# Combining gathers beside the last nodes, a row table of 37 tiles, six row buffers

## The diff under test

The table keeps the results of the first 37 tiles (NKEEP); those of the other 19 (NLATE) stay in SBUF and are added by scatters. So the places can be worked out before the last node blocks: five batches of `locate` of nine (12 columns each, seven of 14 before) run in and around node blocks 46 to 48, and 14 of the 49 combines are placed there and before the late tiles' loop. Six combine buffers stand in place of four. In the loop SyncE asks for the rows of tile s + 3 ahead of the combines' stores, where it asked for those of tile s + 2 in the same turn. On GpSimd, scatters of the last node rows are placed between groups of gathers. The rest of the diff is views, semaphores and the split of one loop step.

```diff
+NKEEP = NSEL - 4
+NLATE = PAIRS - NKEEP
+YZ = NKEEP * 2 * P
 FAR = 1048576.0
-LB = 14
-NB = 4
+LB = 12
+BATCHES = -(-2 * NT // LB)
+COMBS = ((1, 3), (2, 3), (3, 2))
+NB = 6
...
-        def node(n, s=None, j=None, e=None):
+        def node(n, s=None, j=None, e=None, combs=(0, 0)):
 
             last = isinstance(n, int) and n == FULL
             if not last:
@@ -517,15 +527,41 @@
                 tile_w1(s)
             if not last:
                 x_load(n + 1)
+            comb_io(combs[0])
             node_store(n)
             if s is not None:
                 tile_rows(s)
             if j is not None:
                 tile_w2(j)
-                if not_first(j):
+                if not_first(j) and not (isinstance(j, int) and j > NKEEP):
                     y_store(j - 1)
+            comb_io(combs[1])
             if e is not None:
                 expert_store(e)
+
+        def comb_load(t):
+
+            rows, b = rows_of(t), t % NB
+            if t >= NB:
+                sp.wait_ge(s_cst[b], CS0[b] + 16 * (t // NB))
+            sp.wait_ge(s_out, 16 * t + 32)
+            sp.dma_start(comb[b][0:rows, 2, :], out[t * P:t * P + rows, :]).then_inc(s_cxl[b], 16)
+
+        def comb_store(t):
+
+            rows, b = rows_of(t), t % NB
+            sp.wait_ge(s_cd, t + 1)
+            sp.dma_start(out[t * P:t * P + rows, :], comb[b][0:rows, 2, :]).then_inc(s_cst[b], 16)
+
+        def comb_io(count):
+
+            for t in range(done_io[0], min(done_io[0] + count, NT)):
+                comb_store(t)
+                if t + NB - 1 < NT:
+                    comb_load(t + NB - 1)
+            done_io[0] += count
+
+        done_io = [0]
...
-        for n in range(FULL - 1, NT):
-            node(n, s=n - SEL0, j=n - SEL0 - 1)
+        n = FULL - 2
+        node(n, s=n - SEL0, j=n - SEL0 - 1)
+        for t in range(NB - 1):
+            comb_load(t)
+        node(FULL - 1, s=NSEL - 2, j=NSEL - 3, combs=COMBS[0])
+        node(FULL, s=NSEL - 1, j=NSEL - 2, combs=COMBS[1])
         tile_w2(NSEL - 1)
-        y_store(NSEL - 2)
+        comb_io(COMBS[2][0])
...
-        y_store(NSEL - 1)
+        comb_io(COMBS[2][1])
...
+        tile_rows(NSEL + 2, 1)
+
         for k in range(NPOST):
             s = NSEL + k
             if s + 2 < PAIRS:
-                tile_rows(s + 2, s % 2)
                 e = tile_w1(s + 2, s % 2)
-            for c in range(3):
-                comb_io(4 * k + c)
+            if s + 3 < PAIRS:
+                tile_rows(s + 3, (s + 1) % 2)
+            comb_io(3)
             if s + 2 < PAIRS:
                 tile_w2(s + 2, s % 2, e)
-            comb_io(4 * k + 3)
+            comb_io(1)
...
+        def combine(count):
+
+            for t in range(done_g[0], min(done_g[0] + count, NT)):
+                rows, b = rows_of(t), t % NB
+                pool.wait_ge(s_place, t // (LB // 2) + 1)
+                if t >= NB:
+                    pool.wait_ge(s_cd, t - NB + 1)
+                for k in range(2):
+                    pool.indirect_dma_start(out=comb[b][0:rows, k, :], out_offset=None, in_=ytab[:, :],
+                                            in_offset=bass.IndirectOffsetOnAxis(ap=idxc[0:rows, 2 * t + k:2 * t + k + 1], axis=0)
+                                            ).then_inc(s_cg[b], 16)
+            done_g[0] += count
+
+        done_g = [0]
+        t = EIT - CTX_IT - 3
+        scatters(t)
+        pool.wait_ge(s_ys, 32 + 16 * NKEEP)
+        combine(2)
+        scatters(t + 1)
+        combine(8)
+        scatters(t + 2)
+        combine(6)
+        scatters(FULL)
         for k in range(2):
             pool.wait_ge(s_sc[k], 16 * NT + 16)
-
-        pool.wait_ge(s_list, 2)
-        pool.wait_ge(s_ys, 32 + 16 * NSEL)
-        for t in range(NT):
-            rows, b = rows_of(t), t % NB
-            pool.wait_ge(s_list, 2 + t // (LB // 2))
-            if t >= NB:
-                pool.wait_ge(s_cst[b], CS0[b] + 16 * (t // NB))
-            for k in range(2):
-                pool.indirect_dma_start(out=comb[0:rows, b, k, :], out_offset=None, in_=ytab[:, :],
-                                        in_offset=bass.IndirectOffsetOnAxis(ap=idxc[0:rows, 2 * t + k:2 * t + k + 1], axis=0)
-                                        ).then_inc(s_cg[b], 16)
+        combine(NT)
 
         for b in range(NB):
             pool.wait_ge(s_cst[b], CS0[b] + 16 * -(-(NT - b) // NB))
-        for k in range(NPOST):
-            pool.wait_ge(s_yg, NSEL + k + 2)
+        for k in range(NLATE):
+            pool.wait_ge(s_yg, NKEEP + k + 2)
             if k:
-                pool.wait_ge(s_add, 32 * k)
+                pool.wait_ge(s_add, AD0 + 32 * k)
             for a in range(2):
                 pool.indirect_dma_start(out=out[:, :], out_offset=bass.IndirectOffsetOnAxis(ap=toki[:, k, a:a + 1], axis=0),
                                         in_=late[k][:, a, :], in_offset=None, compute_op=ALU.add).then_inc(s_add, 16)
-        pool.wait_ge(s_add, 32 * NPOST)
...
+        def locate(b):
+
+            cols = min(LB, 2 * NT - b * LB)
+            at = slice(b * LB, b * LB + cols)
+            shape = [P, cols, 2 * NKEEP]
+            where = located[:, 0:cols * 2 * NKEEP].rearrange("p (t s) -> p t s", t=cols)
+            lim, far = (t[:, :, :].rearrange("p k s -> p (k s)").unsqueeze(1).to_broadcast(shape) for t in (limit, shift))
+            lch(dve.tensor_tensor(where, slotall[:, at].unsqueeze(2).to_broadcast(shape), lim, ALU.is_ge))
+            lch(dve.tensor_tensor(where, where, far, ALU.mult))
+            lch(dve.reduce_sum(placed[:, at], where, axis=X))
+            lch(dve.scalar_tensor_tensor(out=placed[:, at], in0=placed[:, at], scalar=FAR, in1=slotall[:, at],
+                                         op0=ALU.add, op1=ALU.add))
+            dve.tensor_scalar(idxc[:, at], placed[:, at], float(YZ), None, op0=ALU.min).then_inc(s_place, 1)
+
+        def comb_add(count):
+
+            for t in range(done_c[0], min(done_c[0] + count, NT)):
+                r, b = slice(0, rows_of(t)), t % NB
+                dve.wait_ge(s_cg[b], CG0 + 32 * (t // NB + 1))
+                lch(dve.tensor_tensor(comb[b][r, 0, :], comb[b][r, 0, :], comb[b][r, 1, :], ALU.add))
+                dve.wait_ge(s_cxl[b], CX0 + 16 * (t // NB + 1))
+                dve.tensor_tensor(comb[b][r, 2, :], comb[b][r, 2, :], comb[b][r, 0, :], ALU.add).then_inc(s_cd, 1)
+            done_c[0] += count
+
+        done_c = [0]
...
+            if batch is not None:
+                locate(batch)
+                comb_add(combs[0])
...
+        limits()
+        node(EIT - 1, n, n - 1, s=n - SEL0, j=n - SEL0 - 1)
+        locate(0)
+        locate(1)
+        node(None, FULL - 1, FULL - 2, s=NSEL - 2, j=NSEL - 3, batch=2, combs=COMBS[0])
+        node(None, FULL, FULL - 1, s=NSEL - 1, j=NSEL - 2, batch=3, combs=COMBS[1])
...
+        locate(4)
+        comb_add(COMBS[2][0])
         tile_y(j, 0, j + 1, banks[5])
+        for b in range(5, BATCHES):
+            locate(b)
+        comb_add(COMBS[2][1])
```

More of the change, by code:

```diff
@@ L52 @@
 ZROW = NEXP * CAP
-YZ = NSEL * 2 * P
+NKEEP = NSEL - 4
+NLATE = PAIRS - NKEEP
+YZ = NKEEP * 2 * P
 FAR = 1048576.0
-LB = 14
-NB = 4
+LB = 12
+BATCHES = -(-2 * NT // LB)
+COMBS = ((1, 3), (2, 3), (3, 2))
+NB = 6
 def program(nc, x, src, dst, edge_weight, gnn_W1, gnn_b1, gnn_W2, gnn_b2, Wqkv, Wout, gamma,
@@ L153, in whole @@
     ident16 = sb("ident16", [P, P], F16)
-    wkvh, wkvl = (sb(n, [P, KC, 2 * D], F16) for n in ("wkvh", "wkvl"))
+    wkv = sb("wkv", [P, 2, KC, 2 * D], F16)
+    wkvh, wkvl = wkv[:, 0, :, :], wkv[:, 1, :, :]
     iota8 = sb("iota8", [P, NEXP])
@@ L232, in whole @@
     gates = dabT[:, 600:600 + 2 * PAIRS].rearrange("p (s a) -> p s a", a=2)
-    toki = dabT[:, 328:328 + 2 * NPOST].bitcast(I32).rearrange("p (s k) -> p s k", k=2)
+    toki = dabT[:, 320:320 + 2 * NLATE].bitcast(I32).rearrange("p (s k) -> p s k", k=2)
     idxc = dabT[:, 360:360 + 2 * NT].bitcast(I32)
     slotall = dabT[:, 460:460 + 2 * NT]
-    shift = wallT[:, 0:2 * NSEL].rearrange("p (k s) -> p k s", k=2)
+    shift = wallT[:, 0:2 * NKEEP].rearrange("p (k s) -> p k s", k=2)
     placed = wallT[:, 100:100 + 2 * NT]
-    limit = dabT[:, 720:720 + 2 * NSEL].rearrange("p (k s) -> p k s", k=2)
+    limit = dabT[:, 720:720 + 2 * NKEEP].rearrange("p (k s) -> p k s", k=2)
     g64 = dabT[:, 560:576].rearrange("p (c e) -> p c e", c=KC)
@@ L257, in whole @@
     xlp = acc_flat[:, 8704:9216].bitcast(F16).rearrange("p (h c n) -> p h c n", h=2, c=KC)
-    located = wqkv[:, :, :].rearrange("p c n -> p (c n)")[:, 0:LB * 2 * NSEL].rearrange("p (t s) -> p t s", t=LB)
-    comb = acc_flat[:, 9216:9216 + NB * 3 * D].rearrange("p (b k d) -> p b k d", b=NB, k=3)
+    located = wkv[:, :, :, :].rearrange("p a c n -> p (a c n)").bitcast(F32)
+    comb = [acc_flat[:, 9216 + b * 3 * D:9216 + (b + 1) * 3 * D].rearrange("p (k d) -> p k d", k=3) for b in range(4)]
+    comb += [view[:, 0:3 * D].rearrange("p (k d) -> p k d", k=3)
```

(120 more changed lines are left out.)

## The computation

```python
xn = _layernorm(x)
x = x + gnn(xn, src, dst, edge_weight, ...) + attention(xn[None], ...)[0]
# mixture of experts on layernorm(x), top 2 of 8:
logits = xt @ Wr + br
top_p, top_idx = jax.lax.top_k(softmax(logits), 2)
weights = top_p / top_p.sum(axis=-1, keepdims=True)
h = gelu(einsum('end,edh->enh', xe, W1) + b1[:, None, :])   # H = 1024
y = einsum('enh,ehd->end', h, W2) + b2[:, None, :]
out = (weights[:, :, None] * sel).sum(axis=1)               # sel: y of the two experts
x = x + out
```

## Baseline

| what | value |
|---|---|
| time, median of 3 (range) | 1940.92 us (1935.58 to 1946.92) |
| profiled execution: its time, its span | 1941.81 us, 1940.0 us |
| mean granted TensorE clock | 0.823 of full speed |
| busy share of the span: PE, DVE, ACT, POOL | 76%, 67%, 42%, 59% |
| 1650 to 1700 us: PE, DVE, POOL busy, DMA, traffic | 36.81, 21.24, 20.46 us, 0.68, 226 GB/s |
| 1870 to 1900 us: PE, DVE, POOL busy, DMA, traffic | 0, 0, 14.09 us, 0.38, 42 GB/s |

### One profiled run, no edit

How to read it: one execution, slowest core, us unless ns; L and a number is a source line. 1 busy time by engine, 2 the same in 40 slices (tenths; PEclk the granted TensorE clock), 3 DMA queues, 4 the chain that set the end, 5 groups by cost and what they waited for, 6 DMA issues and landing times. The chain is left out here.

```text
span 1940.0 us, 43810 instructions
## 1 busy us (share of the span) xinstructions
PE 1468.9 (76%) x13365; PEld 1213.3 (63%) x13365; DVE 1308.7 (67%) x4191; ACT 808.4 (42%) x1694; POOL 1137.4 (59%) x1093
## 2 busy tenths in 40 slices
PE   2459967787799989989898989998998655767620
PEld 1237756566577777777777777877776544655520
DVE  6955557777788888888878888888886583434300
ACT  1424423333455555555555554555555332332310
POOL 0446577777777777777777777777760023343244
PEclk9869966666788899888888888888888877888865
DMA  6654447877676676766777766676764557676643
GB/s 205 219 166 139 131 119 264 276 259 250 189 222 209 212 217 219 220 209 214 221 221 223 222 210 208 215 217 209 214 216 137 175 168 252 213 258 205 171 55 38
DMA packets 186710, 387.40 MB, mean 200 GB/s; under 512 B 28509, under 2 KB 135023, under 8 KB 170271
## 3 DMA queue, kind: packets, MB, share of 16 engines
q1 hardware_dynamic: 128380, 244.76, 39.2%
q0 software_dynamic: 54528, 139.13, 24.9%
q10 hardware_dynamic: 3746, 2.83, 0.5%
HBM read 313.62 MB, written 72.98 MB: 199 GB/s over the span
## 5 line engine op out<-in xcount | busy, mean ns | idle before, releaser
L673 POOL DMA_INDIRECT got<-xn_table,idx x832 | 859.8, 1033 | 368.1 <-issue 231.0
L1588 PE MATMUL bank<-arena,stage 128*128 128x256 f16 x1968 | 284.3, 303 | 0.1
L1588 PEld LDWEIGHTS bank<-arena,stage 128*128 128x128 f16 x1968 | 217.0, 112 | 58.2 <-issue 11.2
L1588 PE MATMUL bank<-hot,got 128*128 128x64 f16 x4992 | 191.5, 199 | 65.5 <-DMA got<-xn_table,idx 59.7
L1588 PEld LDWEIGHTS bank<-hot,got 128*128 128x128 f16 x4992 | 178.4, 102 | 84.5 <-DMA got<-xn_table,idx 70.3
L1588 PE MATMUL bank<-stage,arena 128*128 128x256 f16 x1968 | 223.2, 274 | 5.3 <-DMA stage<-w_table 5.3
L708 POOL DMA_INDIRECT acc<-y_table,dabT x98 | 98.0, 1000 | 194.8 <-DMA out_dram<-acc 137.4
L1588 PEld LDWEIGHTS bank<-stage,arena 128*128 128x128 f16 x1968 | 190.7, 98 | 28.1 <-issue 5.6
L1832 PE MATMUL bank<-ident,arena 128*128 128x128 f32 x224 | 50.7, 368 | 145.4 <-DMA arena<-slots 107.8
L684 POOL DMA_INDIRECT slots<-row,slot x98 | 101.4, 1034 | 95.7 <-DVEq L1338 67.0
L835 ACT ACTIVATE arena<-bank,dabT 128x256 f32<-128x256 f32 x328 | 133.3, 472 | 55.9 <-PE bank L1588 55.4
(11 more groups left out here) (298 smaller groups left out, 3064.9 us busy)
## 6 DMA issues: line engine op xcount, KB each, us to landing
stage<-w_table SPq DMA_DIRECT2D x96, 1024.0 KB, 7.0
stage<-in_L_ffn_W_dram SPq DMA_DIRECT2D x16, 1024.0 KB, 12.0
w_table<-arena SPq DMA_DIRECT2D x16, 1024.0 KB, 5.8
arena<-w_table SPq DMA_DIRECT2D x16, 1024.0 KB, 6.9
arena<-slots SPq DMA_DIRECT2D x56, 260.0 KB, 3.5
got<-xn_table,idx POOLq DMA_INDIRECT x832, 3.1
y_table<-xin SPq DMA_DIRECT2D x41, 256.0 KB
arena<-in_L_ffn_b_dram SPq DMA_DIRECT2D x56, 128.0 KB, 5.8
```

The lines of the kernel that those rows point to most:

```text
L673: pool.indirect_dma_start(out=got[h][:, k, :], out_offset=None, in_=xn16_table[:, :], in_offset=bass.IndirectOffsetOnAxis(ap=idx[h][:, k:k ...
L1588: return pe.matmul(o, lhsT, rhs, start=start, stop=stop, **kw)
```

## Timing with the edit

Change in run time: -2.8%.

The changed kernel takes 1886.54 us (median of 4 runs, 1883.25 to 1889.37), the kernel before 1940.57 us beside it: a ratio of 0.9719, 95% interval [0.9686, 0.9752], 54 us less. The profiled execution took 1885.66 us with a span of 1883.5 us.

The account below looks back on a forecast made before the run. The end bounds the kernel: scatters wait until every combined block is stored. Loop start 1590 + turns 149 + store 3 + scatter gaps 88 + 45 = 1875 us for the last scatter's start, then 9.9 to the end: 1885, range 1860 to 1914.

Parts of the forecast that it names:

- Turns of 17 us, 8.75 of them, 149 us: Late tiles' loop: with 14 of 49 combines out, 35 / 4 = 8.75 turns remain, each 17 us instead of 20.3.
- The reason given for not going to 13 us: Late tiles' loop: a turn moves 4.6 MB; at the profile's best short stretch, 278 GB/s, that takes about 16.5 us.
- TensorE's wait for rows is taken away: Late tiles' loop: asking for rows a tile earlier should remove TensorE's idle time, 88.3 us over 12 tiles, 7.4 each.
- The loop still starts near 1590 us: Before the late tiles' loop: smaller, partly earlier locating work cancels delays from 14 additions and the later last row scatter.
- Eleven gaps of the scatters at 8 us and seven at 6.36: Final scatters: four more needed, now running beside tiles; 18 gaps in all, 88 us plus 45 us.
- The way to slower: Loop and scatters: scatters at 9.7 us throughout, turns still 20 us, loop starting 15 us later: 1968 us; slower chance 0.04.

## Afterwards

### Why the prediction was right, and where its steps were off

A combine gathers two rows per node, adds them to a block of the output and stores it; a turn of the loop works one late tile and four combines; the scatters at the end add the late tiles' results to the output, two in a step, one step per late tile. The prediction was 1885 us with a range of 1860 to 1914; 1886.5 us were measured. Its path holds: the last combine's store releases a row of scatters that follow one another to the end, so their start and their number make the time.

**The main cause is the order of the requests in the loop.** SyncE now asks for a late tile's rows a turn earlier, ahead of that turn's combine stores, and this takes TensorE's wait for rows out of the turn. That edit alone, in the kernel before, brought 1937.8 to 1889.4 us; taken out of the changed kernel, it cost 39 us (1925.8). In the kernels that have the edit a turn takes 16.5 to 16.8 us, with 37 or 41 tiles in the table, four or six buffers, and 35 or 49 combines in the loop; without it 20.3 and 21.4 us. The reason is a ring: SyncE asked for the next rows behind the last store of a turn; that store waited for VectorE's last addition, which came after TensorE's products of the turn; and these stood behind the transposes of the rows asked for a turn ago. The chain of waits of the kernel before shows one turn of the ring (L577 is a combine's store, L571 the load of another, L1832 the transposes, L1562 the last addition):

```profile
1656.28 0.44 DVE acc L1562
...
1656.73 0.51 SPq L577
...
1657.29 1.41 SPq L571
...
1659.58 5.78 DMA arena<-slots
...
1665.49 1.09 PE bank L1832 x4
1666.58 8.74 PE bank L1588 x60
...
1676.41 0.44 DVE acc L1562
```

**The rest of the change almost cancels itself.** With the rows asked ahead, it takes the kernel from 0.974 of the time before to 0.9719, and the intervals overlap; without them it was worth 14 us. Its parts are large: putting the 14 early combines back into the loop cost 23.5 us, while leaving out the four scatters that the smaller table adds saved 23.1 us. In the traces, the scatters start 1794.3 - 1742.2 = 52.1 us earlier than with the rows alone, but the row of scatters grows from 88.8 to 131.2 us: four more gaps, and five that lie beside transfers of tiles. The prediction had all of these terms in one sum and did not price the parts. By its own terms the kernel before with the rows alone would take 1590 + 12.25 x 17 + 3 + 92 + 10 = 1903 us, and the rest of the change would be worth another 18; measured were 1889 us and 3. The diff also lets GpSimd's gathers wait for an addition instead of the landing of a store. That did not set the turn: with all 49 combines in the loop it was 16.7 us with the old wait and four buffers, 16.6 with the new one and six.

Step by step:

- *Turns of 17 us, 8.75 of them, 149 us.* Measured: 16.8 us, 143 us from the first addition in the loop to the last. The reason given for not going to 13 us, 4.6 MB a turn at 278 GB/s at best, is not borne out: 309 GB/s were reached between 1600 and 1650 us, while the mean over those 143 us was 252 GB/s, some 4.2 MB a turn. That the turn came out so near is in part luck.
- *TensorE's wait for rows is taken away.* It is (88.3 us before, 1.8 us in the new loop's stretch), but 39 us of waits for weights came in its place. SyncE asks for the weights behind combine loads that wait for stores to land (one store of 12.8 us in the chain, and then 12.0 us for the weights). Whether that queue or the transfers themselves hold the turn at 16.8 us was not tried; the DMA share from the first addition in the loop to the last was 0.88, against 0.71 before.
- *The loop still starts near 1590 us.* It starts at 1593.4, against 1590.7. Both of the opposed effects are there: with no early combines it started at 1581.6. The first scatter was forecast at 1590 + 149 + 3 = 1742 us and came at 1742.2, but by luck: a start 3.4 us late, turns some 6 us short in all, and 5.7 us for addition and store in place of 3 cancel.
- *Eleven gaps of the scatters at 8 us and seven at 6.36.* The mis-sized term. Five took (1790.55 - 1742.22) / 5 = 9.67 us, thirteen (1873.37 - 1790.55) / 13 = 6.37 us. No reason was given for eleven. The last tiles, without combines, followed one another every 10.9 to 12.3 us, and the steps were slow only while loads for tiles moved, to about 1790 us. It came to 131.2 us in all against 133: fewer slow steps, each slower, so that two errors cancel.
- *The way to slower* needed turns that stay at 20 us. Without the rows asked ahead they were 21.4 us, and that kernel was still 14 us faster than before.

The Trainium skill, page "DMA: Bandwidth & Descriptors", section "Rules for kernel authors", has the rule that the edit follows: issue a transfer early, compute, and wait for it late. The trace agrees: TensorE's 88.3 us of waits for rows between 1600 and 1840 us are gone from that stretch by the one edit, though 51.3 us of waits for weights came in their place.

### What to carry to other kernels

On an engine that issues transfers in order, a request that waits for nothing new must not stand behind a store that waits for the consumer of that same request: look in the chain of waits for such a ring, and ask a turn ahead before anything is rebuilt. When a stage is shortened by moving work to serial steps at the end, price those steps twice, alone and beside the transfers of the work that still runs. Test each part of a bundle alone: here one request moved a turn ahead gave 48 us, the whole bundle 54.

### What the runs showed of the hardware

The step of an accumulating scatter pair took 6.37 us on the mean when no loads for tiles moved beside it, and 9.67 us beside them. The difference is in the landing: 3.6 to 3.9 us against 5.5 to 8.7 us in the chain of waits. The slow steps go with the traffic, not with the engines' work on a tile. Two windows of the changed kernel, each one step long (the step from 1760.73 us took 11.25 us, the one from 1790.55 us took 6.40), have TensorE busy throughout, at a DMA share of 0.91 and of 0.38. The third line is the first step in the kernel with the rows alone: VectorE and ScalarE worked for 3.37 and 5.02 us of it, the DMA share was 0.40, and the step took 6.5 us.

```profile
1760.70:1772.00 11.30, 11.30 (x106) 10.18 (x104) 5.01 (x11) 6.81 (x16) 3.11 (x3) 1.00 0.91 255
...
1790.50:1797.00 6.50, 6.50 (x62) 5.83 (x60) 0.69 (x1) 0.91 (x2) 3.15 (x3) 1.00 0.38 40
```

```profile
1794.30:1800.80 6.50, 5.79 (x54) 4.97 (x53) 3.37 (x5) 5.02 (x12) 3.28 (x2) 1.00 0.40 63
```

The Trainium skill, page "Trainium Kernel Development and Optimization", section "Quick Reference", says that transfers issued from the Sync, Scalar and GPSIMD queues all run on the same 16 DMA engines and interleave. The trace agrees as far as it goes: GpSimd's steps slow down beside loads that SyncE issues, to 9.67 us, and take 6.37 us again when these are over.

TensorE's granted clock was on the mean 0.77 to 0.86 of full speed in windows of 50 us of the loop before (1600 to 1800 us), where it stood for rows each turn. In the kernel after it was 1.00 (2.4 GHz throughout) from 1750 to 1800 us, where TensorE was busy for 47.3 of 50 us. Right behind the wait for rows the transposes of a tile took 428 ns each on the mean, and 273 ns in the loop of the changed kernel, where that wait was gone.
